# Scan of a state-space layer: state on both partition halves, and another order of work in a slot

## The chip, the cores and the metric

One Trainium2 chip, 8 cores, the same program on each; the cores share no data in this stage. The metric is the device time of the slowest core in microseconds (us). The kernel before took 2347.31 us (median of 3 runs, 2338.15 to 2354.11).

## The reference

Four layers run on 8192 rows of 128 channels: graph attention, a Mamba-2 block, a dense graph product, and a mixture of experts. The change lies in the Mamba-2 block, which every core computes in full (L = 8192, chunks of 128 rows, 4 heads of 64 channels, state of 64):

```python
zxbcdt = x @ W_in
z, xBC, dt = jnp.split(zxbcdt, [D_INNER, D_INNER + CONV_DIM], axis=-1)
...
xBC = jax.nn.silu(conv)
xh, Bmat, Cmat = jnp.split(xBC, [D_INNER, D_INNER + D_STATE], axis=-1)
...
xdt = xh * dtc[..., None]
Y_diag = jnp.einsum('bcln,bcsn,bhcls,bcshp->bclhp', Cc, Bc, Lmat, xdt)
decay_states = jnp.exp(A_cum[..., -1:] - A_cum)
states = jnp.einsum('bcln,bhcl,bclhp->bchpn', Bc, decay_states, xdt)
chunk_decay = jnp.exp(A_cum[..., -1])

def step(h, inp):
    s, d = inp
    return (h * d[..., None, None] + s, h)
_, prevs = jax.lax.scan(step, jnp.zeros_like(states[:, 0]), (jnp.moveaxis(states, 1, 0), jnp.moveaxis(chunk_decay, 2, 0)))
prevs = jnp.moveaxis(prevs, 0, 1)
Y_off = jnp.einsum('bcln,bchpn,bhcl->bclhp', Cc, prevs, jnp.exp(A_cum))
Y = (Y_diag + Y_off + xh * D[:, None]).reshape(Bsz, L, D_INNER)
Y = Y * jax.nn.silu(z)
Y = Y * jax.lax.rsqrt(jnp.mean(Y * Y, axis=-1, keepdims=True) + EPS) * norm_w
out = Y @ W_out
return out @ W_lin + b_lin
```

## The kernel before

The scan walks 64 slots, one for each chunk of 128 rows; 4 slots make a block of 512 rows, in which the projections, the convolution taps, the gates and the elementwise products of y are done, spread over the slots. In slot q, TensorE turns the rows of chunk q+1, projects the output of a chunk of two blocks ago, multiplies the groups (C by B) of chunk q+1, works out y of chunk q, projects later channels, and gathers chunk q's share of the state. VectorE masks the group product, makes the mixing matrix and the decayed columns of C, adds the state (`hs`), and has the taps, gates and silus of the block between. GpSimd scales the rows and decays the state; ScalarE does copies, exponentials and tanh. The state and the group product share one PSUM bank, `ps_v`, so the group product of chunk q+1 waits until VectorE has read the state sum of chunk q-1. The state of a head lies on one half of the partitions and zeros on the other (`hs` has 256 columns), which is why `xrow` holds B twice with zeros between.

Of the kernel before, what the change touches and what calls it, by code (L numbers as in the profile page):

```python
# [16 lines left out]
ALU = mybir.AluOpType  # L17
ACT = mybir.ActivationFunctionType
# [3 lines left out]
P = 128  # L22
# [837 lines left out]
def mamba_layer(nc, x, att_d, cum_d, square, w_zdt, w_xbc, conv_w, conv_b, dt_bias, a_log, d_skip, norm_w, w_out_t, w_lin,  # L860
# [7 lines left out]
    with keep:  # L868
# [13 lines left out]
        decay = k.sb("decay", [P, 2, NT, HM])  # L882
# [10 lines left out]
        hs = k.sb("hs", [P, 2, DI])  # L893
# [137 lines left out]
        with ExitStack() as ctx:  # L1031
# [62 lines left out]
            with nc.Block() as block:  # L1094
# [47 lines left out]
                def _(act):  # L1142
# [53 lines left out]
                    for i in range(2):  # L1196
                        nc.scalar.activation(decay[:, i, :, :], sums_at(1 + i)
                                             .rearrange("p (t h) -> p t h", h=HM), ACT.Exp).then_inc(exps, 1)
# [133 lines left out]
        with ExitStack() as ctx:  # L1332
# [5 lines left out]
            xrow = s.sb("xrow", [P, 2, DI + 3 * S])  # L1338
            xdt = s.sb("xdt", [P, 2, DI])
            xdec = s.sb("xdec", [P, 2, DI])  # L1340
            hd = s.sb("hd", [P, DI])
            zt = s.sb("zt", [P, BLK])
            zs = s.sb("zs", [P, 2, BLK])
# [15 lines left out]
            def b_places(q):  # L1359

                return xrow[:, q % 2, DI:].rearrange("p (k s) -> p k s", k=3)[:, 0::2, :]
# [18 lines left out]
            with nc.Block() as block:  # L1380
                @block.sync
                def _(sp):
                    load_decays(sp, 1)
                    for i in range(2, NT):
                        load_gaps(sp, i)
                        load_decays(sp, i)
                        if i % TB == 1 and i > TB:
                            double_columns(sp, i // TB)

                @block.gpsimd  # L1390
                def _(pool):
                    def per_head(v):
                        return v.unsqueeze(2).to_broadcast([P, HM, PM])

                    def scale_rows(i):

                        p = i % 2
                        pool.wait_ge(sem["xrow_ready"], i + 1)
                        if i >= 2:

                            pool.wait_ge(sem["y_ps"], i - 1)
                        nc.gpsimd.tensor_tensor(heads(xdt[:, p, :]), heads(xrow[:, p, 0:DI]), per_head(dt[:, i, :]),
                                                ALU.mult).then_inc(sem["xdt_ready"], 1)
                        pool.wait_ge(sem["xdt_ready"], i + 1)
                        nc.gpsimd.tensor_tensor(heads(xdec[:, p, :]), heads(xdt[:, p, :]),
                                                per_head(decay[:, 0, i, :]), ALU.mult).then_inc(sem["xdec_ready"], 1)

                    nc.gpsimd.memset(xrow[:, :, DI + S:DI + 2 * S], 0.0).then_inc(sem["cleared"], 1)
                    scale_rows(0)
                    for q in range(NT - 1):  # L1410

                        if q > 0:
                            pool.wait_ge(sem["hs_ready"], q)
                        nc.gpsimd.tensor_tensor(heads(hd[:, :]), heads(hs[:, q % 2, :]), per_head(decay[:, 1, q, :]),  # L1414
                                                ALU.mult).then_inc(sem["hd_ready"], 1)
                        scale_rows(q + 1)

                @block.scalar
                def _(act):
# [16 lines left out]
                    def take_rows(i):  # L1436
                        act.wait_ge(sem["x_ps"], i + 1)
                        out_landed(act, i - 1)
                        if i >= 2:

                            act.wait_ge(sem["st_ps"], i - 1)
                        nc.scalar.activation(xrow[:, i % 2, 0:DI], ps_a[:, 0:DI], ACT.Copy)
                        nc.scalar.activation(b_places(i), ps_a[:, DI:DI + S].unsqueeze(1).to_broadcast([P, 2, S]),
                                             ACT.Copy).then_inc(sem["xrow_ready"], 1)
# [79 lines left out]
                def _(dve):  # L1524
# [26 lines left out]
                    def add_state(q):  # L1551
                        dve.wait_ge(sem["st_ps"], q + 1)
                        dve.wait_ge(sem["hd_ready"], q + 1)
                        nc.vector.tensor_tensor(hs[:, 1 - q % 2, :], hd[:, :], ps_v[:, STATE_AT:STATE_AT + DI],  # L1554
                                                ALU.add).then_inc(sem["hs_ready"], 1)
# [11 lines left out]
                    def apply_gate(m, g):  # L1567
                        dve.wait_ge(sem["skipped"], 2 * m + g + 1)
                        dve.wait_ge(sem["zs_ready"], 2 * m + g + 1)
                        yy = y[:, m % 2, g, :]  # L1570
                        nc.vector.tensor_tensor(yy, yy, zs[:, g, :], ALU.mult).then_inc(sem["y_ready"], 1)

                    def make_gate(n, g):
                        dve.wait_ge(sem["zt_done"], 2 * n + g + 1)
                        if n > 0:
                            dve.wait_ge(sem["y_ready"], 2 * (n - 1) + g + 1)
                        nc.vector.scalar_tensor_tensor(out=zs[:, g, :], in0=zt[:, :], scalar=1.0,  # L1577
# [10 lines left out]
                    for q in range(NT):  # L1588
                        n, r, _ = place(q)
                        taps = [step for m, g in due(q, 1) for step in convolve(dve, m, g)]  # L1590

                        def tap():
                            if taps:
                                taps.pop(0)()

                        if q > 0:
                            add_state(q - 1)
                        if n >= 1 and r >= 2:
                            apply_gate(n - 1, r - 2)
                        tap()  # L1600
                        if q + 1 < NT:
                            mask_products(q + 1)
                        for m, g in z_due(q - 1):
                            make_gate(m, g)
# [5 lines left out]
                        while taps:  # L1610
                            tap()
                        for g, lag in SILU_LAG:
                            for m, f in due(q, lag):
                                if f == g:
                                    silu(dve, m, g)
# [14 lines left out]
                def _(pe):  # L1630
# [13 lines left out]
                    def gather_state(q):  # L1644
                        if q == 0:
                            pe.wait_ge(sem["cleared"], 3)
# [3 lines left out]
                        by_pair = xdec[:, q % 2, :].rearrange("p (j k d) -> p j k d", j=2, k=2)  # L1650
                        to = ps_v[:, STATE_AT:STATE_AT + DI].rearrange("p (j k d) -> p j k d", j=2, k=2)
                        for k in range(2):
                            op = nc.tensor.matmul(to[:, :, k, :], xrow[:, q % 2, DI + k * S:DI + k * S + P],  # L1653
                                                  by_pair[:, :, k, :], start=True, stop=True)
# [14 lines left out]
                    def work_out(q):  # L1669
# [20 lines left out]
                        for pair in range(2):  # L1690
                            op = nc.tensor.matmul(ps_y[:, n % 2, pair, cols], hs[:, p, pair * P:(pair + 1) * P],
                                                  cd[:, p, pair, :], start=False, stop=True, skip_group_check=True)
# [36 lines left out]
                    for q in range(NT):  # L1729
                        n, r, _ = place(q)  # L1730
                        if q + 1 < NT:
                            turn_columns(q + 1)
                        if n >= 2:
# [7 lines left out]
                        if q + 1 < NT:  # L1741
                            multiply_groups(q + 1)
# [493 lines left out]
```

## Time and profile before

| | before |
|---|---|
| time, median of 3 (us) | 2347.31 |
| the profiled execution's own time (us) | 2340.63 |
| its span, slowest core (us) | 2338.9 |
| spans of the 8 cores (us) | 2322.1 to 2338.9 |
| TensorE busy, whole span | 89% |
| VectorE busy, whole span | 89% |
| ScalarE busy, whole span | 80% |
| GpSimd busy, whole span | 10% |

The span is the time from the first to the last instruction of a core. The busy shares are averages over the four layers, which have different limits. These are the busy tenths of 40 equal slices of the span, 58.5 us each, and the clock granted to TensorE in tenths; the scan runs from about 1703 to 2070 us, slices 30 to 36:

```profile
PE   4099999999999999999999999993778999979999
DVE  6899999999999999999999999996878888875266
ACT  4399999999999999999999999982667777742122
POOL 0000000100010010001001000100334444410000
PEclk8599999999999999999999999996579989889999
```

### The profile page before, as it was taken

To read this page: it belongs to the slowest core of one execution; us is meant where nothing else is said; L and a number is where in the kernel's file an instruction comes from. 1 tells how busy PE (TensorE), PEld (TensorE's weight loads), DVE (VectorE), ACT (ScalarE), POOL (GpSimd) and SP (SyncE) were. 2 spreads that over 40 slices of the span, in tenths; PEclk is the share of its full clock that TensorE was granted. 3 is DMA by queue.
4 is the path that set the end of the run, shared out by engine and by line. 5 is a ranking of instruction groups with operands and counts; after the bars stand their busy time and mean duration, and the time that the engine had idled before them with its cause. 6 is when DMAs were issued, how large, how long until landed. Compare 5 with 4: busy or idle time off the path is not lost. (4 is left out here: it accounts for less than half of the span.)

```text
span 2338.9 us, 64792 instructions; the slowest of 8 cores (2322.1 to 2338.9 us)
## 1 busy us (share of the span) xinstructions
PE 2093.1 (89%) x27857; PEld 1864.3 (80%) x27857; DVE 2088.0 (89%) x3021; ACT 1865.4 (80%) x2506; POOL 239.4 (10%) x280
## 2 busy tenths in 40 slices
PE   4099999999999999999999999993778999979999
PEld 4099999999999999999999999993646666644465
DVE  6899999999999999999999999996878888875266
ACT  4399999999999999999999999982667777742122
POOL 0000000100010010001001000100334444410000
PEclk8599999999999999999999999996579989889999
DMA  8676665665755656656666566304122322249500
GB/s 257 180 184 174 205 200 195 207 185 199 212 180 202 210 184 206 199 200 187 202 206 194 188 212 200 109 2 136 46 75 83 82 77 83 83 157 315 189 5 5
DMA packets 156633, 375.03 MB, mean 160 GB/s; under 512 B 16741, under 2 KB 60517, under 8 KB 155066
## 3 DMA queue, kind: packets, MB, share of 16 engines
q1 hardware_dynamic: 152922, 369.10, 51.1%
q8 instruction: 219, 3.59, 0.6%
q10 hardware_dynamic: 3424, 1.79, 0.5%
q14 instruction: 68, 0.56, 0.1%
HBM read 361.52 MB, written 5.11 MB: 157 GB/s over the span
## 5 line engine op out<-in xcount | busy, mean ns | idle before, releaser
L697 ACT ACTIVATE att_side<-gat_left,gat_right 128x1024 fp8e4<-128x1024 f32 x1320 | 1385.8, 1137 | 40.8 <-DVE att_sel L791 39.7
L811 PE MATMUL att_ps_v<-gat_vals,att_sel 128*128 128x132 f16 x16384 | 1134.4, 221 | 105.5 <-DVE att_sel L791 92.2
L811 PEld LDWEIGHTS att_ps_v<-gat_vals,att_sel 128*128 128x128 fp8e4 x16384 | 1000.0, 97 | 117.2 <-DVE att_sel L791 104.1
L819 PE MATMUL att_ps_v<-gat_vals,gat_mask 128*128 128x132 f16 x8192 | 697.0, 220 | 0.0
L791 DVE TENSOR_TENSOR att_sel<-att_side,gat_mask 128x1024 uint32<-128x1024 uint32 x512 | 627.0, 1228 | 12.8 <-issue 3.3
L819 PEld LDWEIGHTS att_ps_v<-gat_vals,gat_mask 128*128 128x128 fp8e4 x8192 | 536.3, 96 | 0.0
L775 DVE TENSOR_SCALAR att_side<-gat_left,att_neg_right 128x1024 uint8<-128x1024 f32 x728 | 524.7, 755 | 0.0
L150 DVE TENSOR_SCALAR gat_mask<-gat_adjr 128x2048 uint8<-128x2048 f32 (+1 forms) x273 | 317.7, 1164 | 23.1 <-DMA gat_adjr<-in_adj_w_dram 14.5
L141 POOL TENSOR_TENSOR gat_adjr<-gat_adjr,gat_ident 128x128 f32<-128x128 f32 x64 | 57.7, 906 | 1433.8 <-DMA gat_adjr<-in_adj_w_dram 1433.6
L1007 DVE SCALAR_TENSOR_TENSOR ssm_cv<-ssm_raw,ssm_cw,ssm_cv 128x512 f32<-128x512 f32 x144 | 120.2, 836 | 3.9 <-ACT ssm_raw L994 1.5
L1947 ACT ACTIVATE gnn_th<-gnn_ps_h 128x512 f32<-128x512 f32 (+1 forms) x48 | 28.6, 596 | 96.9 <-PE gnn_ps_h L2152 94.2
L1427 ACT ACTIVATE scan_ex<-ssm_crow,ssm_cum 128x128 f32<-128x128 f32 x256 | 82.1, 412 | 3.1 <-PEq L1094 3.1
L2087 DVE SCALAR_TENSOR_TENSOR gnn_pa<-gnn_th,gnn_ps_h 128x512 f32<-128x512 f32 (+1 forms) x48 | 32.9, 686 | 56.2 <-ACT gnn_th L1947 56.0
L1653 PEld LDWEIGHTS scan_ps_v<-scan_xdec,scan_xrow 128*128 128x128 f32 x252 | 45.6, 227 | 39.1 <-issue 36.9
L1414 POOL TENSOR_TENSOR scan_hd<-ssm_hs,ssm_decay 128x256 f32<-128x256 f32 x63 | 58.5, 928 | 168.1 <-DVE ssm_hs L1554 168.1
L2168 PEld LDWEIGHTS gnn_ps_y<-gnn_w,gnn_hh 128*128 128x128 f32 (+1 forms) x384 | 49.8, 191 | 28.3 <-DVE gnn_hh L2091 15.2
L2139 PE MATMUL gnn_ps_h<-gnn_adjr,rows_yo 128*128 128x512 f32 x128 | 58.0, 616 | 15.3 <-DMA gnn_adjr<-in_adj_own_dram 14.2
L1641 PE MATMUL scan_ps_v<-ssm_cc,ssm_bc 64*128 64x128 f32 x128 | 32.3, 334 | 41.9 <-DVE ssm_hs L1554 21.8
L2139 PEld LDWEIGHTS gnn_ps_h<-gnn_adjr,rows_yo 128*128 128x128 f32 x128 | 25.1, 198 | 47.5 <-issue 47.5
L1027 PE MATMUL ssm_ps_r<-ssm_ut,ssm_wx 128*128 128x512 f32 x96 | 60.0, 715 | 0.6 <-DVE scan_zs L1577 0.6
L1641 PEld LDWEIGHTS scan_ps_v<-ssm_cc,ssm_bc 64*128 64x128 f32 x128 | 20.1, 196 | 49.4 <-DVE ssm_hs L1554 26.4
L2139 PE MATMUL gnn_ps_b<-gnn_adjr,rows_yo 128*128 128x512 f32 x128 | 55.7, 593 | 0.0
(296 smaller groups left out, 2069.0 us busy)
## 6 DMA issues: line engine op xcount, KB each, us to landing
gat_adjr<-in_adj_w_dram SPq DMA_DIRECT2D x512, 512.0 KB, 5.1
gnn_adjr<-in_adj_own_dram SPq DMA_DIRECT2D x16, 2048.0 KB, 14.8
ssm_crow<-cum_d SPq DMA_DIRECT2D x64, 256.0 KB, 3.4
gat_left<-left_t SPq DMA_DIRECT2D x120, 128.0 KB, 6.2
ssm_erow<-cum_d SPq DMA_DIRECT2D x128, 64.0 KB, 2.6
gat_mask<-in_x_dram SPq DMA_DIRECT2D x4, 1024.0 KB, 11.6
att_d<-att_att SPq DMA_DIRECT2D x8, 512.0 KB, 5.8
rows_xr<-in_x_dram SPq DMA_DIRECT2D x4, 1024.0 KB, 12.1
```

Of the source, the lines that this page charges most:

```text
L141: self.nc.gpsimd.tensor_tensor(diag, diag, ident, ALU.add).then_inc(self.diag_done, 1)
L150: self.nc.vector.tensor_scalar(mask.rearrange("p t i -> p (t i)"), self.adjr[:, u:u + tiles, :].rearrange("p t i -> p (t i)"), 0.0, float( ...
L697: op = nc.scalar.activation(side[:, step % SIDE_RING, hh, j % ST, :], left[:, run % 2, hh, :], ACT.Sigmoid, bias=right[:, t, h:h + 1], sca ...
L775: nc.vector.tensor_scalar(side[:, step % SIDE_RING, hh, j % ST, :].bitcast(U8), left[:, run % 2, hh, :], neg_right[:, t, h:h + 1], float(ONE),
L791: nc.vector.tensor_tensor(sel32[:, step % SEL_RING], side32[:, step % SIDE_RING], rows.unsqueeze(1).to_broadcast([P, HP, ST * WB // 4]), A ...
L811: nc.tensor.matmul(ps[:, b, hh * HC:(hh + 1) * HC], sel[:, step % SEL_RING, hh, i, b * P:(b + 1) * P].bitcast(F8), vals[:, k * ST + i, pai ...
L819: return nc.tensor.matmul(ps[:, b, 0:COLS].rearrange("p (h x) -> p h x", h=HP)[:, :, HC // 2:HC], masks.place(mask, w * NT + t).squeeze(1) ...
L1007: op = nc.vector.scalar_tensor_tensor(out=cv[:, g, :], in0=raw[:, n % 2, g, j:j + BLK], scalar=cw[:, channels(g), j:j + 1], in1=cv[:, g, : ...
L1027: nc.tensor.matmul(ps_r[:, bank_of("conv", n, g), :], wx[:, channels(g) * P:(channels(g) + 1) * P], ut[:, n * BLK:(n + 1) * BLK], start=Tr ...
L1414: nc.gpsimd.tensor_tensor(heads(hd[:, :]), heads(hs[:, q % 2, :]), per_head(decay[:, 1, q, :]), ALU.mult).then_inc(sem["hd_ready"], 1)
L1427: op = nc.scalar.activation(ex[:, i % 2, h, :], crow[:, i % CROW_RING, h * P:(h + 1) * P], ACT.Relu, bias=cum[:, i * HM + h:i * HM + h + 1 ...
L2139: op = nc.tensor.matmul(bank(b), hid[:, j, :], adjr[:, u, j % SWEEP_TILES, :], start=(j == 0), stop=(j == NT - 1), skip_group_check=True)
```

## The change

The state of two heads is laid over the two partition halves, so `hs`, `hd` and the state's part of `ps_v` have 128 columns in place of 256; the state's matmuls write one half of the partitions each, and the products of the state with C are four of 64 rows by 64 columns in place of two of 128 by 128. `decay` is split into `decay` and `whole` (by halves). B is copied once into `xrow`. TensorE multiplies the groups right behind the turned columns. The doubled columns of C are fetched one turn of the loop earlier. The gates `zs` have two buffers by block parity. VectorE adds the state at the end of its slot's main work instead of at the start of the next slot, and the gate products of y move to the end of the slots.

```diff
--- before.py
+++ after.py
@@ -879,7 +879,8 @@
         upto = k.sb("upto", [P, P])
         dt = k.sb("dt", [P, NT, HM])
         cum = k.sb("cum", [P, NT * HM])
-        decay = k.sb("decay", [P, 2, NT, HM])
+        decay = k.sb("decay", [P, NT, HM])
+        whole = k.sb("whole", [P, NT, 2])
         crow = k.sb("crow", [P, CROW_RING, HM * P])
         erow = k.sb("erow", [P, EROW_RING, 2, P])
         HALO = TAPS - 1
@@ -890,7 +891,7 @@
         xs = k.sb("xs", [P, 2, 2, BLK])
         bc = k.sb("bc", [P, 2, BLK])
         cc = k.sb("cc", [P, 2, BLK])
-        hs = k.sb("hs", [P, 2, DI])
+        hs = k.sb("hs", [P, 2, 2 * PM])
         ps_r = k.ps("r", [P, 2, BLK])
         names = ("raw_ps raw_ready conv_done tanh_done xs_ready exp_done g_ps x_ps "
                  "gap_ready gm_ready mx_ready cd_ready xrow_ready xdt_ready xdec_ready y_ps st_ps hd_ready hs_ready "
@@ -1193,9 +1194,13 @@
                         act.dma_start(cum_d[v, :, :].rearrange("(s r) l -> r s l", s=2), cumt[:, v, :, :]
                                       ).then_inc((cum_out, exp_out)[v], 16)
                     act.wait_ge(sums_ps, 3)
-                    for i in range(2):
-                        nc.scalar.activation(decay[:, i, :, :], sums_at(1 + i)
-                                             .rearrange("p (t h) -> p t h", h=HM), ACT.Exp).then_inc(exps, 1)
+                    nc.scalar.activation(decay[:, :, :], sums_at(1).rearrange("p (t h) -> p t h", h=HM),
+                                         ACT.Exp).then_inc(exps, 1)
+                    for half in range(2):
+                        rows = slice(half * S, (half + 1) * S)
+                        nc.scalar.activation(whole[rows, :, :], sums_at(2)[rows, :]
+                                             .rearrange("p (t j k) -> p t j k", j=2, k=2)[:, :, :, half],
+                                             ACT.Exp).then_inc(exps, 1)
                     for g in range(1, G):
                         tanh(act, 0, g)
 
@@ -1335,12 +1340,12 @@
             gm = s.sb("gm", [P, 2, P])
             mx = s.sb("mx", [P, 2, HM, P])
             cd = s.sb("cd", [P, 2, 2, P])
-            xrow = s.sb("xrow", [P, 2, DI + 3 * S])
+            xrow = s.sb("xrow", [P, 2, DI + S])
             xdt = s.sb("xdt", [P, 2, DI])
             xdec = s.sb("xdec", [P, 2, DI])
-            hd = s.sb("hd", [P, DI])
+            hd = s.sb("hd", [P, 2 * PM])
             zt = s.sb("zt", [P, BLK])
-            zs = s.sb("zs", [P, 2, BLK])
+            zs = s.sb("zs", [P, 2, 2, BLK])
             y = s.sb("y", [P, 2, 2, BLK])
             sq = s.sb("sq", [P, 2, BLK])
 
@@ -1356,9 +1361,8 @@
             def heads(v):
                 return v.rearrange("p (h d) -> p h d", h=HM)
 
-            def b_places(q):
-
-                return xrow[:, q % 2, DI:].rearrange("p (k s) -> p k s", k=3)[:, 0::2, :]
+            def by_pair(v):
+                return v.rearrange("p (j d) -> p j d", j=2)
 
             def place(q):
 
@@ -1384,7 +1388,7 @@
                     for i in range(2, NT):
                         load_gaps(sp, i)
                         load_decays(sp, i)
-                        if i % TB == 1 and i > TB:
+                        if i % TB == 0:
                             double_columns(sp, i // TB)
 
                 @block.gpsimd
@@ -1403,16 +1407,15 @@
                                                 ALU.mult).then_inc(sem["xdt_ready"], 1)
                         pool.wait_ge(sem["xdt_ready"], i + 1)
                         nc.gpsimd.tensor_tensor(heads(xdec[:, p, :]), heads(xdt[:, p, :]),
-                                                per_head(decay[:, 0, i, :]), ALU.mult).then_inc(sem["xdec_ready"], 1)
-
-                    nc.gpsimd.memset(xrow[:, :, DI + S:DI + 2 * S], 0.0).then_inc(sem["cleared"], 1)
+                                                per_head(decay[:, i, :]), ALU.mult).then_inc(sem["xdec_ready"], 1)
+
                     scale_rows(0)
                     for q in range(NT - 1):
 
                         if q > 0:
                             pool.wait_ge(sem["hs_ready"], q)
-                        nc.gpsimd.tensor_tensor(heads(hd[:, :]), heads(hs[:, q % 2, :]), per_head(decay[:, 1, q, :]),
-                                                ALU.mult).then_inc(sem["hd_ready"], 1)
+                        nc.gpsimd.tensor_tensor(by_pair(hd[:, :]), by_pair(hs[:, q % 2, :]),
+                                                whole[:, q, :].unsqueeze(2).to_broadcast([P, 2, PM]), ALU.mult).then_inc(sem["hd_ready"], 1)
                         scale_rows(q + 1)
 
                 @block.scalar
@@ -1439,8 +1442,7 @@
                         if i >= 2:
 
                             act.wait_ge(sem["st_ps"], i - 1)
-                        nc.scalar.activation(xrow[:, i % 2, 0:DI], ps_a[:, 0:DI], ACT.Copy)
-                        nc.scalar.activation(b_places(i), ps_a[:, DI:DI + S].unsqueeze(1).to_broadcast([P, 2, S]),
+                        nc.scalar.activation(xrow[:, i % 2, :], ps_a[:, 0:DI + S],
                                              ACT.Copy).then_inc(sem["xrow_ready"], 1)
 
                     def take_gate(n, g):
@@ -1551,7 +1553,7 @@
                     def add_state(q):
                         dve.wait_ge(sem["st_ps"], q + 1)
                         dve.wait_ge(sem["hd_ready"], q + 1)
-                        nc.vector.tensor_tensor(hs[:, 1 - q % 2, :], hd[:, :], ps_v[:, STATE_AT:STATE_AT + DI],
+                        nc.vector.tensor_tensor(hs[:, 1 - q % 2, :], hd[:, :], ps_v[:, STATE_AT:STATE_AT + 2 * PM],
                                                 ALU.add).then_inc(sem["hs_ready"], 1)
 
                     def add_skip(m, g):
@@ -1568,13 +1570,14 @@
                         dve.wait_ge(sem["skipped"], 2 * m + g + 1)
                         dve.wait_ge(sem["zs_ready"], 2 * m + g + 1)
                         yy = y[:, m % 2, g, :]
-                        nc.vector.tensor_tensor(yy, yy, zs[:, g, :], ALU.mult).then_inc(sem["y_ready"], 1)
+                        nc.vector.tensor_tensor(yy, yy, zs[:, m % 2, g, :], ALU.mult).then_inc(sem["y_ready"], 1)
 
                     def make_gate(n, g):
                         dve.wait_ge(sem["zt_done"], 2 * n + g + 1)
-                        if n > 0:
-                            dve.wait_ge(sem["y_ready"], 2 * (n - 1) + g + 1)
-                        nc.vector.scalar_tensor_tensor(out=zs[:, g, :], in0=zt[:, :], scalar=1.0,
+                        if n >= 2:
+
+                            dve.wait_ge(sem["y_ready"], 2 * (n - 2) + g + 1)
+                        nc.vector.scalar_tensor_tensor(out=zs[:, n % 2, g, :], in0=zt[:, :], scalar=1.0,
                                                        in1=ps_r[:, bank_of("z", n, g), :], op0=ALU.add,
                                                        op1=ALU.mult).then_inc(sem["zs_ready"], 1)
 
@@ -1588,31 +1591,30 @@
                     for q in range(NT):
                         n, r, _ = place(q)
                         taps = [step for m, g in due(q, 1) for step in convolve(dve, m, g)]
-
-                        def tap():
-                            if taps:
-                                taps.pop(0)()
-
-                        if q > 0:
-                            add_state(q - 1)
-                        if n >= 1 and r >= 2:
-                            apply_gate(n - 1, r - 2)
-                        tap()
+                        silus = [(m, g) for g, lag in SILU_LAG for m, f in due(q, lag) if f == g]
+                        for m, g in z_due(q - 1):
+                            make_gate(m, g)
                         if q + 1 < NT:
                             mask_products(q + 1)
-                        for m, g in z_due(q - 1):
-                            make_gate(m, g)
+                        if r == 2:
+                            for m, g in silus:
+                                silu(dve, m, g)
                         if q + 1 < NT:
                             make_mixing(q + 1)
                             decay_columns(q + 1)
                         if n >= 1 and r < 2:
                             add_skip(n - 1, r)
-                        while taps:
-                            tap()
-                        for g, lag in SILU_LAG:
-                            for m, f in due(q, lag):
-                                if f == g:
-                                    silu(dve, m, g)
+                        if r == 3 and taps:
+                            taps.pop(0)()
+                        if q + 1 < NT:
+                            add_state(q)
+                        for step in taps:
+                            step()
+                        if n >= 1 and r >= 2:
+                            apply_gate(n - 1, r - 2)
+                        if r != 2:
+                            for m, g in silus:
+                                silu(dve, m, g)
                     for g in range(2):
                         add_skip(NB - 1, g)
                         apply_gate(NB - 1, g)
@@ -1642,16 +1644,13 @@
                                          stop=True).then_inc(sem["g_ps"], 1)
 
                     def gather_state(q):
-                        if q == 0:
-                            pe.wait_ge(sem["cleared"], 3)
                         pe.wait_ge(sem["xdec_ready"], q + 1)
                         if q + 1 < NT:
                             pe.wait_ge(sem["gm_ready"], q + 2)
-                        by_pair = xdec[:, q % 2, :].rearrange("p (j k d) -> p j k d", j=2, k=2)
-                        to = ps_v[:, STATE_AT:STATE_AT + DI].rearrange("p (j k d) -> p j k d", j=2, k=2)
+                        rows = xdec[:, q % 2, :].rearrange("p (j k d) -> p j k d", j=2, k=2)
                         for k in range(2):
-                            op = nc.tensor.matmul(to[:, :, k, :], xrow[:, q % 2, DI + k * S:DI + k * S + P],
-                                                  by_pair[:, :, k, :], start=True, stop=True)
+                            op = nc.tensor.matmul(ps_v[k * S:(k + 1) * S, STATE_AT:STATE_AT + 2 * PM],
+                                                  xrow[:, q % 2, DI:DI + S], rows[:, :, k, :], start=True, stop=True)
                         op.then_inc(sem["st_ps"], 1)
 
                     def turn_columns(i):
@@ -1688,8 +1687,11 @@
                         if q > 0:
                             pe.wait_ge(sem["hs_ready"], q)
                         for pair in range(2):
-                            op = nc.tensor.matmul(ps_y[:, n % 2, pair, cols], hs[:, p, pair * P:(pair + 1) * P],
-                                                  cd[:, p, pair, :], start=False, stop=True, skip_group_check=True)
+                            for k in range(2):
+                                half = slice(k * S, (k + 1) * S)
+                                op = nc.tensor.matmul(ps_y[half, n % 2, pair, cols], hs[half, p, pair * PM:(pair + 1) * PM],
+                                                      cd[half, p, pair, :], start=False, stop=True,
+                                                      skip_group_check=True)
                         op.then_inc(sem["y_ps"], 1)
 
                     def project_z(n, g):
@@ -1730,6 +1732,7 @@
                         n, r, _ = place(q)
                         if q + 1 < NT:
                             turn_columns(q + 1)
+                            multiply_groups(q + 1)
                         if n >= 2:
                             if q + 1 == NT:
                                 pe.wait_ge(sem["xrow_ready"], NT)
@@ -1738,8 +1741,6 @@
                             project_out(n - 2, r, ps_a[:, OUT_AT:OUT_AT + C])
                             if r in SUMS_AT:
                                 sum_squares(n - 2, SUMS_AT.index(r))
-                        if q + 1 < NT:
-                            multiply_groups(q + 1)
                         work_out(q)
                         for kind, m, g in projected_in(q):
                             (project_z if kind == "z" else lambda m, g: project(pe, m, g))(m, g)
```

## Rows read from the trace of the kernel before

**Rows 1.** The tile `hs`: count, min/median/max ns, first and last start.

```profile
L1554 DVE TENSOR_TENSOR ssm_hs<-scan_hd,scan_ps_v x63: 405/416/422, 1709.7 to 2063.1; 128x256 f32<-128x256 f32 x63
```

**Rows 2.** Busy us by engine in the scan, and TensorE's granted clock.

```profile
core 4: us, PE busy (x) PEld busy (x) DVE busy (x) ACT busy (x) POOL busy (x), PEclk, DMA share, GB/s
...
1706.00:2062.00 356.00, 317.49 (x1886) 226.41 (x1886) 309.83 (x517) 265.45 (x751) 155.48 (x188) 0.89 0.28 79
```

**Rows 3.** Groups, 1640 to 2010 us: busy us, mean ns, idle before and its releasers.

```profile
L1414 POOL TENSOR_TENSOR scan_hd<-ssm_hs,ssm_decay 128x256 f32<-128x256 f32 x53 | 49.1, 927 | 145.3 <-DVE ssm_hs L1554 145.3
...
L1691 PE MATMUL scan_ps_y<-scan_cd,ssm_hs 128*128 128x128 f32 x212 | 42.9, 332 | 0.0
...
L1653 PE MATMUL scan_ps_v<-scan_xdec,scan_xrow 128*128 128x128 f32 x212 | 37.3, 305 | 0.6 <-DVE scan_gm L1527 0.6
...
L1641 PE MATMUL scan_ps_v<-ssm_cc,ssm_bc 64*128 64x128 f32 x108 | 27.5, 337 | 38.0 <-DVE ssm_hs L1554 20.1 <-DMA ssm_cc<-ssm_bc 11.4 <-PEq L1094 6.2
...
L1554 DVE TENSOR_TENSOR ssm_hs<-scan_hd,scan_ps_v 128x256 f32<-128x256 f32 x52 | 21.7, 417 | 13.2 <-PE scan_ps_v L1653 13.2
...
L1527 DVE TENSOR_TENSOR scan_gm<-scan_ps_v,ssm_upto 128x128 f32<-128x128 f32 x54 | 15.6, 289 | 22.5 <-PE scan_ps_v L1641 22.1
```

## The prediction

> The change acts in the scan alone: 64 slots of 5.7 us each [rows 1]. No single engine fills a slot. In 356 us of the scan TensorE is busy for 317.5, VectorE for 309.8, ScalarE for 265.5 [rows 2], so the pace is set by a loop that passes between TensorE and VectorE. TensorE's gap lies almost wholly before the group product (L1641): 38.0 us of idling, of which 20.1 ended with the state sum of VectorE and 11.4 with the doubled columns [rows 3]. VectorE in turn idles 22.5 us for that product and 13.2 us for the state's matmuls [rows 3].
>
> The change loosens both ends. The product comes before the output projection, the state sum before the last taps and gate, and the doubled columns are fetched a slot earlier. TensorE has 38.5 us of idle time in the stage [rows 2]; I estimate that about 25 us go. The state's matmuls (305 ns a pass, four passes a slot) should pair up on column halves, and the state sum, 417 ns for 256 columns, should come near the 289 ns that 128 columns of the mask product take [rows 3]: 0.13 us a slot on VectorE and some 0.15 us on TensorE, together worth about 8 us. GpSimd's 927 ns decay of the state halves too, off the path. Against it, VectorE now waits for the state's matmuls with taps queued behind: I give back 5 us. Sum: 25 + 8 - 5 = 28 us, from 2347 to 2319 us. VectorE, at 302 us of needed work, forbids much over 50 us.
>
> The strongest way to no gain or a loss: the eight quarter-size matmuls that replace the four passes of L1691 (332 ns each) don't overlap, adding 0.4 us a slot to TensorE, and VectorE stalls at the state sum for about as long as it did for the product; then the time is about 2355 us.
>
> I predict 2319 us, 2298 to 2343; chances 0.58 for faster by over 1%, 0.37 within 1%, 0.05 slower by over 1%.

## The result, and the profile after

The change made the kernel slower.

| | before | after |
|---|---|---|
| time, median of 18 runs each (us) | 2348.93 | 2371.06 |
| ratio, with its 95% interval | | 1.0099 (1.0083 to 1.0114) |
| the profiled execution's span, slowest core (us) | 2338.9 | 2365.0 |
| spans of the 8 cores (us) | 2322.1 to 2338.9 | 2353.5 to 2365.0 |
| scan: first to last state sum, mean of the 8 cores (us) | 354.0 | 382.0 |
| TensorE busy in it (us) | 314.8 | 342.1 |
| TensorE idle in it (us) | 39.2 | 39.9 |
| VectorE idle in it (us) | 47.3 | 102.0 |
| mean granted TensorE clock in it | 0.897 | 0.846 |
| time at the lower clock in it (us) | 72.7 | 117.5 |

The ratio leaves out executions in which one die ran slower than the other. The last six rows are each core's stretch between the start of its first and of its last state sum, with the busy time and clock of that stretch, averaged over eight cores. A mean granted clock of 1 is 2.4 GHz and one of 0.5 is 1.2 GHz, so the time at the lower clock is the length times (1 - clock) times 2; each core's clock is read to two decimals, which makes these times good to about 1 us. The scan alone grew by 28 us. The whole kernel grew by 22.

The same slices and engines of the page after (busy tenths of 40 equal slices, then the granted clock). The scan lies in slices 30 to 36:

```profile
PE   5099999999999999999999999993789889879999
DVE  6899999999999999999999999987787766765266
ACT  4399999999999999999999999864576666643122
...
PEclk8599999999999999999999999995698878879999
```

TensorE looks as busy as before, VectorE is a tenth or two less busy, and in slices 31 to 36 the clock stands at 7 or 8 where it stood at 8 or 9.

The tile view of the state `hs` after, which answers to [rows 1], with the granted clock and busy time that answer to [rows 2], on the slowest core:

```profile
L1556 DVE TENSOR_TENSOR ssm_hs<-scan_hd,scan_ps_v x63: 272/287/290, 1707.6 to 2089.2; 128x128 f32<-128x128 f32 x63
```

```profile
core 1: us, PE busy (x) PEld busy (x) DVE busy (x) ACT busy (x) POOL busy (x), PEclk, DMA share, GB/s
...
1710.00:2088.00 378.00, 338.23 (x2108) 201.88 (x2107) 277.67 (x511) 254.61 (x678) 133.37 (x184) 0.85 0.27 74
```

The sum of the state did fall, from 416 to 287 ns, yet a slot now takes (2089.2 - 1707.6) / 62 = 6.2 us against 5.7.

The groups of 1640 to 2010 us after, which answer to [rows 3] (busy us, mean ns of one, idle time before them and what ended it). The row of L1704, the output projection, had no idle time before:

```profile
L1692 PE MATMUL scan_ps_y<-scan_cd,ssm_hs 64*64 64x128 f32 x400 | 40.8, 334 | 0.0
L1417 POOL TENSOR_TENSOR scan_hd<-ssm_hs,ssm_whole 128x128 f32<-128x128 f32 x50 | 40.5, 810 | 79.3 <-DVE ssm_hs L1556 79.3
L1704 PE MATMUL scan_ps_a<-ssm_wc,scan_y 128*128 128x128 f32 x168 | 33.1, 325 | 15.4 <-DVE scan_y L1573 15.4
...
L1643 PE MATMUL scan_ps_v<-ssm_cc,ssm_bc 64*128 64x128 f32 x102 | 25.1, 328 | 12.6 <-DVE ssm_hs L1556 6.4 <-PEq L1095 6.2
...
L1652 PE MATMUL scan_ps_v<-scan_xdec,scan_xrow 128*64 128x128 f32 x196 | 24.2, 330 | 0.0
...
L1529 DVE TENSOR_TENSOR scan_gm<-scan_ps_v,ssm_upto 128x128 f32<-128x128 f32 x51 | 14.4, 281 | 2.4 <-PE scan_ps_v L1643 2.4
L1556 DVE TENSOR_TENSOR ssm_hs<-scan_hd,scan_ps_v 128x128 f32<-128x128 f32 x49 | 13.9, 284 | 74.3 <-PE scan_ps_v L1652 74.2
```

The waits around the group product went as they were meant to: TensorE's idle time before it fell from 38.0 to 12.6 us, the wait for the doubled columns left the row, and VectorE's before the mask product fell from 22.5 to 2.4 us. Two others came. VectorE stands 74.3 us before the state sum (13.2 before), and TensorE waits 15.4 us for y.

One block's start on the slowest core after, from the timeline (start us, duration, engine, line; idle time before in brackets), VectorE and the passes of TensorE that matter:

```profile
1865.65 0.44 PE L1652 MATMUL scan_ps_v<-scan_xdec,scan_xrow 128*64 128x128 f32 x4
...
1866.14 0.29 DVE L1556 TENSOR_TENSOR ssm_hs<-scan_hd,scan_ps_v 128x128 f32<-128x128 f32 x1 [1.48 <-PE scan_ps_v L1652]
...
1866.34 1.55 DVE L1008 SCALAR_TENSOR_TENSOR ssm_cv<-ssm_raw,ssm_cw,ssm_cv 128x512 f32<-128x512 f32 x2
...
1866.51 0.46 PE L1643 MATMUL scan_ps_v<-ssm_cc,ssm_bc 64*128 64x128 f32 x2
...
1867.82 0.68 DVE L1573 TENSOR_TENSOR scan_y<-scan_y,scan_zs 128x512 f32<-128x512 f32 x1
...
1868.55 1.01 PE L1704 MATMUL scan_ps_a<-ssm_wc,scan_y 128*128 128x128 f32 x4 [1.58 <-DVE scan_y L1573]
```

The same stretch by microseconds (the first number after the length is TensorE's busy time, the third from the end its granted clock):

```profile
1867.00:1868.00 1.00, 0.00 (x0) 0.00 (x0) 0.96 (x3) 0.96 (x4) 0.35 (x1) 1.00 0.41 150
1868.00:1869.00 1.00, 0.45 (x3) 0.45 (x4) 0.97 (x3) 0.56 (x1) 0.00 (x0) 0.91 0.17 51
1869.00:1870.00 1.00, 1.00 (x9) 0.78 (x10) 1.00 (x3) 0.35 (x2) 0.00 (x0) 0.50 0.00 0
1870.00:1871.00 1.00, 1.00 (x10) 0.67 (x8) 0.42 (x1) 1.00 (x5) 0.76 (x2) 0.50 0.00 0
1871.00:1872.00 1.00, 1.00 (x9) 0.67 (x6) 0.00 (x0) 0.97 (x4) 0.47 (x1) 0.50 0.26 78
```

VectorE waits 1.48 us for the state's matmuls and only then has two taps and the gate product of y. TensorE, done with the group product at 1867.0, stands 1.58 us until that y is there, and as it starts again its clock falls from 1.0 to 0.50, and each pass takes up to twice its time.

Waits for y are not the only ones behind which the clock falls. Half a block later TensorE waits for `xs`, the channels of the next chunk after VectorE's silu, and for the state sum:

```profile
1884.18 0.44 PE L1664 MATMUL scan_ps_a<-ssm_ident,ssm_xs 128*128 128x128 f32 x2 [0.55 <-DVE ssm_xs L1023]
...
1885.31 0.48 PE L1643 MATMUL scan_ps_v<-ssm_cc,ssm_bc 64*128 64x128 f32 x2 [0.50 <-DVE ssm_hs L1556]
```

```profile
1884.00:1885.00 1.00, 0.64 (x3) 0.34 (x3) 1.00 (x4) 1.00 (x3) 0.00 (x0) 1.00 0.61 184
1885.00:1886.00 1.00, 0.69 (x4) 0.57 (x5) 1.00 (x4) 0.56 (x3) 0.66 (x1) 0.94 0.20 66
1886.00:1887.00 1.00, 1.00 (x7) 1.00 (x6) 0.96 (x3) 0.00 (x0) 0.12 (x1) 0.50 0.16 48
```

On the eight cores together the clock fell 164 times in the scan: 78 times right behind a wait for y and 83 times right behind a wait for `xs`. The stretches that began behind y make 34 us a core, those behind `xs` 82 us; 20 of the 104 waits for y came while the clock was already low. TensorE's waits for `xs` were 1.6 us before and are 9.0 us now.

### The profile page after: what moved, and what is told of

It reads as the page before. It is cut to its first block and busy times, and to the rows that moved or that the text cites. A ratio compares the mean times of both kernels' runs of the same rounds, so it can differ in the third digit from the quotient of the medians.

```text
span 2365.0 us, 65238 instructions; the slowest of 8 cores (2353.5 to 2365.0 us)
## 1 busy us (share of the span) xinstructions
PE 2120.0 (90%) x28113; PEld 1845.6 (78%) x28113; DVE 2060.1 (87%) x3021; ACT 1857.3 (79%) x2443; POOL 217.7 (9%) x279
## 5 line engine op out<-in xcount | busy, mean ns | idle before, releaser
L150 DVE TENSOR_SCALAR gat_mask<-gat_adjr 128x2048 uint8<-128x2048 f32 (+1 forms) x273 | 317.8, 1165 | 19.4 <-DMA gat_adjr<-in_adj_w_dram 14.8
L1008 DVE SCALAR_TENSOR_TENSOR ssm_cv<-ssm_raw,ssm_cw,ssm_cv 128x512 f32<-128x512 f32 x144 | 113.7, 790 | 3.6 <-ACT ssm_raw L995 0.7
L1556 DVE TENSOR_TENSOR ssm_hs<-scan_hd,scan_ps_v 128x128 f32<-128x128 f32 x63 | 17.9, 284 | 96.3 <-PE scan_ps_v L1652 96.3
L1028 PE MATMUL ssm_ps_r<-ssm_ut,ssm_wx 128*128 128x512 f32 x96 | 73.8, 863 | 3.3 <-DVE scan_zs L1580 2.1
L1000 ACT ACTIVATE ssm_th<-ssm_cv 128x512 f32<-128x512 f32 x48 | 30.1, 630 | 55.2 <-DVE ssm_cv L1008 55.1
L1445 ACT ACTIVATE scan_xrow<-scan_ps_a 128x320 f32<-128x320 f32 x64 | 27.5, 429 | 49.5 <-PE scan_ps_a L1715 33.3
L1704 PE MATMUL scan_ps_a<-ssm_wc,scan_y 128*128 128x128 f32 x224 | 44.2, 325 | 18.6 <-DVE scan_y L1573 18.6
L1652 PEld LDWEIGHTS scan_ps_v<-scan_xdec,scan_xrow 128*64 128x64 f32 x252 | 13.9, 150 | 59.2 <-issue 54.7
```

What stands on the lines that cost most here:

```text
L150: self.nc.vector.tensor_scalar(mask.rearrange("p t i -> p (t i)"), self.adjr[:, u:u + tiles, :].rearrange("p t i -> p (t i)"), 0.0, float( ...
L1008: op = nc.vector.scalar_tensor_tensor(out=cv[:, g, :], in0=raw[:, n % 2, g, j:j + BLK], scalar=cw[:, channels(g), j:j + 1], in1=cv[:, g, : ...
L1028: nc.tensor.matmul(ps_r[:, bank_of("conv", n, g), :], wx[:, channels(g) * P:(channels(g) + 1) * P], ut[:, n * BLK:(n + 1) * BLK], start=Tr ...
```

## The experiments

The first four ran beside each other, the last two in a second batch. Each ratio is to the kernel before in runs of the same batch. The scan columns are made as in the table above, from each kernel's profiled execution; one row is of six cores, for a reason given with that run.

| kernel | ratio (interval) | scan (us) | TensorE idle (us) | at the lower clock (us) |
|---|---|---|---|---|
| before | 1 | 354.0 | 39.2 | 72.7 |
| after | 1.0099 (1.0083 to 1.0114) | 382.0 | 39.9 | 117.5 |
| layout alone | 1.0094 (1.0044 to 1.0144) | 369.1 | 38.8 | 88.7 |
| all but the layout | 1.0189 (1.0139 to 1.0239) | 395.1 | 56.6 | 113.9 |
| after, gate product ahead of the state sum (six cores) | 1.0002 (0.9964 to 1.0040) | 348.9 | 29.9 | 65 |
| after, VectorE's order of before | 0.9950 (0.9904 to 0.9996) | 336.7 | 31.1 | 38.8 |
| the same, gate product at the slot's end | 1.0023 (0.9991 to 1.0055) | 352.6 | 40.4 | 54.7 |
| after, wait filled with matmuls | 0.9985 (0.9937 to 1.0034) | 358.1 | 21.5 | 52.0 |

### The layout of the state alone

The kernel before with this part of the diff, and the smaller `hs`, `hd`, `xrow` and `whole` that go with it:

```diff
-                            op = nc.tensor.matmul(to[:, :, k, :], xrow[:, q % 2, DI + k * S:DI + k * S + P],
-                                                  by_pair[:, :, k, :], start=True, stop=True)
+                            op = nc.tensor.matmul(ps_v[k * S:(k + 1) * S, STATE_AT:STATE_AT + 2 * PM],
+                                                  xrow[:, q % 2, DI:DI + S], rows[:, :, k, :], start=True, stop=True)
...
-                            op = nc.tensor.matmul(ps_y[:, n % 2, pair, cols], hs[:, p, pair * P:(pair + 1) * P],
-                                                  cd[:, p, pair, :], start=False, stop=True, skip_group_check=True)
+                            for k in range(2):
+                                half = slice(k * S, (k + 1) * S)
+                                op = nc.tensor.matmul(ps_y[half, n % 2, pair, cols], hs[half, p, pair * PM:(pair + 1) * PM],
+                                                      cd[half, p, pair, :], start=False, stop=True,
+                                                      skip_group_check=True)
```

> Two theories for the 23 us lost. ORDER: VectorE waits at the state sum for the state's matmuls (86.7 us against 14.8 before) with the taps and the gate products of y queued behind, so TensorE waits for y at the start of a block (18.6 us) and passes go by at the lower clock. LAYOUT: the 64x64 and 128x64 matmuls stand for more changes of tile shape and less of the array at work, and so for more time at the lower clock (0.85 against 0.89). This kernel is the one before with the layout of the state alone. ORDER expects 2330 to 2348 us, granted clock in the scan about 0.89, since the matmuls and the sum only shrink. LAYOUT expects 2365 us or more and a clock of about 0.85.

Measured: 1.0094, a scan of 369.1 us, 15.1 us more than before, at a clock of 0.880. ORDER missed here. LAYOUT has the time, but not the clock of 0.85: the layout costs time by itself, with TensorE idle no more than before (38.8 against 39.2 us). Two slots at the full clock show one part of it. TensorE's timeline in a slot of the kernel before, from the state's products to the output projection:

```profile
1806.13 0.71 PE L1691 MATMUL scan_ps_y<-scan_cd,ssm_hs 128*128 128x128 f32 x4
1806.68 1.02 PE L1697 MATMUL ssm_ps_r<-ssm_ut,ssm_wz 128*128 128x512 f32 x2
1807.54 0.61 PE L1653 MATMUL scan_ps_v<-scan_xdec,scan_xrow 128*128 128x128 f32 x4
1807.99 0.38 PE L1665 MATMUL scan_ps_a<-ssm_ident,ssm_xs 128*128 128x128 f32 x2
1808.30 0.27 PE L1666 MATMUL scan_ps_a<-ssm_ident,ssm_bc 64*128 64x64 f32 x1
1808.50 0.71 PE L1702 MATMUL scan_ps_a<-ssm_wc,scan_y 128*128 128x128 f32 x4
```

and the same slot's work with the layout alone:

```profile
1819.70 0.65 PE L1692 MATMUL scan_ps_y<-scan_cd,ssm_hs 64*64 64x128 f32 x8
1820.29 1.13 PE L1699 MATMUL ssm_ps_r<-ssm_ut,ssm_wz 128*128 128x512 f32 x2
1821.34 0.44 PE L1652 MATMUL scan_ps_v<-scan_xdec,scan_xrow 128*64 128x128 f32 x4
1821.71 0.44 PE L1664 MATMUL scan_ps_a<-ssm_ident,ssm_xs 128*128 128x128 f32 x2
1822.08 0.27 PE L1665 MATMUL scan_ps_a<-ssm_ident,ssm_bc 64*128 64x64 f32 x1
1822.28 0.71 PE L1704 MATMUL scan_ps_a<-ssm_wc,scan_y 128*128 128x128 f32 x4
```

From the state's products to the output projection it was 2.37 us and is 2.58. The eight small passes do overlap (0.59 us to the next group, against 0.55). The gather itself is shorter (0.37 against 0.45), but it no longer follows the projection's second pass at once: 1.05 us after the projection's start in place of 0.86, and the turn behind it takes 0.37 in place of 0.31. Over all cores and slots the medians of these steps are 0.86 and 1.06, 0.45 and 0.37, 0.32 and 0.37, 0.55 and 0.59. The sum is 0.21 us a slot, at most 13 us in 63 slots. Where a second projection follows the first, with tiles of 128*128 as well, the step between the two grew from 0.86 to 0.96 us; so about half of the 0.20 us comes behind the 64*64 passes and half ahead of the 128*64 ones. Both are places where the tile shape now changes. By the Trainium skill, "TensorEngine Tiling (Array Packing)", Key Properties, a change of tiling mode (not of the tile alone) drains TensorE; the steps above agree.

This is not the whole of the 15.1 us, and the parts don't simply add. The scan also spent 16.0 us more at the lower clock, worth 8.0 us, and its length less half the time at the lower clock grew by only 7 us (from 318 to 325). VectorE's mask product waited 42.4 us for the group product, against 28.0 before. That the tile shapes cost time is argued from the steps; no run changed them alone.

### All of the change but the layout

The changed kernel with the parts above taken back.

> The changed kernel with the old layout of the state (256 columns, zeros on the other half, B copied twice) and everything else of the change: the order of TensorE and VectorE, the two gate buffers, the earlier fetch of the doubled columns. ORDER expects 2365 to 2385 us, with VectorE still waiting for some 80 us at the state sum. LAYOUT expects 2325 to 2345 us, that is, the loss gone.

Measured: 1.0189, a median of 2388 us, a little beyond what ORDER gave; a scan of 395.1 us, 41.1 us more than before, with 89.7 us of VectorE waiting at the state sum and 22.9 us of TensorE waiting for y (means of the eight cores). The loss sits in the order first (TensorE's and VectorE's are both changed here); the layout is not needed for it. In this order the layout even gains 13 us (382.0 against 395.1); that it does so because the shorter gather and sum lie on the loop that now sets the pace is argued, not shown.

### The gate product ahead of the state sum

```diff
+                        if n >= 1 and r >= 2:
+                            apply_gate(n - 1, r - 2)
                         if q + 1 < NT:
                             add_state(q)
                         for step in taps:
                             step()
-                        if n >= 1 and r >= 2:
-                            apply_gate(n - 1, r - 2)
```

> The changed kernel with one step moved: VectorE has the gate product of y (slots 2 and 3 of a block) right ahead of the state sum in place of behind the taps. It then falls into time in which VectorE only waited for the state's matmuls. ORDER, in the form that the late gate product starves TensorE's output projection, expects TensorE's 18.6 us of waiting for y to go, and some of the time at the lower clock with it: 2338 to 2355 us. If the waiting at the state sum with the taps behind is what costs, the wait for y goes and the time stays at 2362 us or more. LAYOUT expects 2360 us or more as well.

Measured: 1.0002, a median of 2349.31 us, within the 2338 to 2355 of ORDER. In the profiled execution cores 0 and 1 had a granted clock of 0.81, between the two levels, for about 120 us of the scan, and took 369 us for it; no other scan of this document shows that level. One row of core 0 (the granted clock is third from the end):

```profile
1722.00:1724.00 2.00, 2.00 (x12) 0.79 (x10) 1.97 (x4) 0.76 (x2) 0.00 (x0) 0.81 0.14 41
```

The other six cores took 344.5 to 350.3 us, 348.9 on average (354.0 with the two), and they are compared here. The one move took 33.1 us from the scan (382.0 to 348.9), more than the 28.0 that the change had added. TensorE's idle time fell by 10.0 us and the time at the lower clock by some 52 us, worth 26. The two groups of 1640 to 2010 us on the slowest core:

```profile
L1704 PE MATMUL scan_ps_a<-ssm_wc,scan_y 128*128 128x128 f32 x176 | 33.9, 319 | 0.0
...
L1556 DVE TENSOR_TENSOR ssm_hs<-scan_hd,scan_ps_v 128x128 f32<-128x128 f32 x51 | 14.5, 284 | 42.0 <-PE scan_ps_v L1652 41.9
```

The wait for y is gone. Much of VectorE's waiting is still there, since the taps are behind the sum as before this move.

### VectorE's whole order as it was before

The changed kernel with this taken back in VectorE's loop (the first lines of a slot; the rest as in the kernel before):

```diff
+                        if q > 0:
+                            add_state(q - 1)
+                        if n >= 1 and r >= 2:
+                            apply_gate(n - 1, r - 2)
+                        tap()
...
-                        if q + 1 < NT:
-                            add_state(q)
-                        for step in taps:
-                            step()
-                        if n >= 1 and r >= 2:
-                            apply_gate(n - 1, r - 2)
```

> The changed kernel with the whole order of VectorE's slot as it was before (the state sum of the slot before first, then the gate product, a tap, the mask product, and so on); layout, TensorE's order, the two gate buffers and the earlier fetch stay as changed. ORDER expects 2345 us or less, and VectorE's wait at the state sum back near 15 us. LAYOUT expects 2365 us or more. If TensorE's new order alone is the cause (the group product ahead of the output projection, waiting for a state sum), the time is 2355 us or more with TensorE idle before the group product.

Measured: 0.9950, a scan of 336.7 us: 45.3 us less than with the change, 17.3 us less than before. TensorE's new order, the earlier fetch and the second gate buffer are thus no cause of the loss: against the layout alone (369.1 us) they bring 32.4 us. Of these, TensorE's idle time is only 7.7 us (38.8 to 31.1); the time at the lower clock fell by 49.9 us, worth 25. The runs that the ratio counts average 2334.9 us, under the 2345 of ORDER and far under the 2365 of LAYOUT. The groups of 1640 to 2010 us on the slowest core, and its busy times and clock (third from the end) in the scan:

```profile
L1644 PE MATMUL scan_ps_v<-ssm_cc,ssm_bc 64*128 64x128 f32 x116 | 27.8, 320 | 34.7 <-DVE ssm_hs L1556 28.2 <-PEq L1095 6.4
...
L1529 DVE TENSOR_TENSOR scan_gm<-scan_ps_v,ssm_upto 128x128 f32<-128x128 f32 x58 | 16.6, 286 | 3.1 <-PE scan_ps_v L1644 3.1
L1556 DVE TENSOR_TENSOR ssm_hs<-scan_hd,scan_ps_v 128x128 f32<-128x128 f32 x56 | 15.8, 282 | 10.2 <-PE scan_ps_v L1653 10.1
```

```profile
1710.00:2062.00 352.00, 312.72 (x2204) 193.14 (x2203) 308.66 (x545) 257.65 (x686) 140.46 (x187) 0.94 0.39 82
```

### The gate product alone late, in the old order

The kernel of the last section with one step moved:

```diff
-                        if n >= 1 and r >= 2:
-                            apply_gate(n - 1, r - 2)
                         tap()
...
                         while taps:
                             tap()
+                        if n >= 1 and r >= 2:
+                            apply_gate(n - 1, r - 2)
```

> The kernel in which VectorE's whole order was put back (scan 337 us from the first to the last state sum, mean of the eight cores, against 354 before and 382 with the change) with one step moved again: the gate product of y (slots 2 and 3 of a block) from right behind the state sum to the end of the slot. Theory GATE: its late place alone is the main cause, since y of a block is then ready only after TensorE has come to the output projection of slot 0; expected are waits of TensorE for y of 12 us or more, a lower granted clock (0.90 or less against 0.94), and a scan of 350 to 370 us, in all some 20 us more than without the move. Theory SUM: the state sum ahead of the taps is what costs, and the gate product matters only together with it; then the scan stays within 337 to 345 us.

Measured: 1.0023, a scan of 352.6 us, 15.9 us more than without the move; the clock 0.923 against 0.943, with 15.9 us more at the lower clock, worth 8.0 us. The scan is within the 350 to 370 us of the theory GATE. The clock fell, but not to 0.90, and the place was another: TensorE never waited for y here. In this order the state sum follows the late gate product on VectorE, so the delay came out a step earlier, as a wait of the mask product for the group product (12.4 us against 2.2) and, on TensorE, of the group product for the sum (34.7 against 31.2) and of the turned columns for `xs` (6.6 against 0.7). A late gate product thus costs time also where it doesn't starve the output projection. On the whole kernel the intervals of the two ratios just overlap (1.0023 from 0.9991, 0.9950 to 0.9996); the scans of the single cores stand apart, 349.5 to 354.5 us against 332.5 to 340.7.

### The wait filled

```diff
+                        if r == 1 and n >= 2:
+                            for _ in range(3):
+                                nc.tensor.matmul(ps_v[:, 2 * P:4 * P], wx[:, 0:P], ut[:, 0:2 * P], start=True, stop=True)
                         nc.tensor.matmul(ps_v[:, 0:P], bc[0:S, u, cols], cc[0:S, u, cols], start=True,
```

> The changed kernel with work added: in slot 0 of a block TensorE multiplies three 128 by 256 products that nobody reads, ahead of the group product, in the stretch in which it otherwise comes to wait for y (1.5 us, 13 to 14 times). At the full clock they take about 1.3 us each time, 18 us in all. Theory CLOCK: most of the 28 us that the scan grew by is TensorE at the lower clock (117 us at it against 73 before, so 22 us of work time), and the clock falls in the wake of that idle stretch; with the stretch filled the time at the lower clock falls by 20 us or more, and the scan is shorter than with the change, 360 to 375 us, though work was added. Theory WAIT: the waiting itself is the loss and the clock only follows the work there is; then the scan is 382 us or more.

Measured: 0.9985, a scan of 358.1 us, 23.9 us less than with the change although work was added. The time at the lower clock fell from 117.5 to 52.0 us (65.5 us, worth 32.8). The added passes took 24.2 us a core, where 18 were expected. The groups of 1640 to 2010 us on the slowest core:

```profile
L1707 PE MATMUL scan_ps_a<-ssm_wc,scan_y 128*128 128x128 f32 x176 | 31.6, 303 | 0.1
...
L1645 PE MATMUL scan_ps_v<-ssm_ut,ssm_wx 128*128 128x256 f32 x72 | 21.5, 440 | 0.1
...
L1556 DVE TENSOR_TENSOR ssm_hs<-scan_hd,scan_ps_v 128x128 f32<-128x128 f32 x52 | 14.8, 284 | 55.3 <-PE scan_ps_v L1655 55.3
```

VectorE's order is that of the change, and it still waits at the sum. But the output projection follows at once, and the useless passes cost less than the clock they keep. The theory CLOCK holds, with a scan 2 us under its range. The idle stretch does most of its harm through the clock that falls behind it. More time at the lower clock went than had begun right behind the waits for y (34 us): what had begun behind the waits for `xs` fell too, from 82 to 37 us. With the change, 20 low stretches ran on into the next wait for y; whether their end explains all of this is open.

## Why the prediction was wrong

The prediction was 2319 us, 28 us less than before, with 0.58 for faster by over 1%. Measured were 22 us more.

**The main cause.** VectorE's new order in a slot: the state sum stands at its end, waiting for the state's matmuls, and the convolution taps and the gate product of y stand behind that wait. With VectorE's order put back and the rest of the change kept, the scan took 336.7 us in place of 382.0, and the kernel was at 0.9950 of the time before in place of 1.0099. The larger part is the gate product: moved ahead of the state sum, alone, it took 33.1 of those 45.3 us back (a scan of 348.9 us, on the six cores whose clock kept to the two levels), and the kernel stood at 1.0002. Put late alone in the old order it cost 15.9 us. With the change TensorE needs that y for the first output projection of the next block. It stood for it for 18.5 us in the scan, and behind 78 of 104 such waits (eight cores) its clock fell from 2.4 to 1.2 GHz. It fell as often, 83 times, behind TensorE's waits for `xs`, the channels that VectorE's silu makes, which rose from 1.6 to 9.0 us. The time at the lower clock in the scan rose from 72.7 to 117.5 us.

In the prediction's own terms, the scan gained 32.4 us where 25 were forecast, lost 15.1 where 8 were to be gained, and lost 45.3 where 5 were given back: 28.0 us more in place of 28 less. That the two 28s are alike is chance.

Point by point:

- *The pace is set by a loop between TensorE and VectorE; 25 us of TensorE's idle time go.* The direction held, the way did not. With the group product moved up, the doubled columns fetched earlier and the gates in two buffers, and VectorE left in its old order, the mask product's wait for the group product fell from 28.0 to 2.2 us and the wait for the doubled columns from 15.3 to 0 (means of the cores). These parts brought 32.4 us (scan of 369.1 with the layout alone, 336.7 with them too). But TensorE's idle time fell by 7.7 us only, as its wait for the state sum grew from 22.7 to 31.2 us; most of the gain, 25 us, was less time at the lower clock, which the forecast had no term for. That 32.4 came near 25 is in good part luck.
- *VectorE waits for the state's matmuls with taps queued behind, for which 5 us were given back.* This is the step that failed. The wait at the state sum rose from 14.8 to 96.2 us, and the new order of VectorE cost 45.3 us. The prediction saw the wait and gave it 5 us without a working. It didn't follow what stood behind the wait to the engine that needed it: the gate product of y, which TensorE wants first thing in the next block.
- *The sum was made of waits and durations at one speed.* It had no term for the clock. TensorE's idle time in the scan hardly changed (39.2 and 39.9 us), while its busy time rose by 27.3 us. At the lower clock it spent 117.5 us in place of 72.7; a microsecond there does half a microsecond's work, so this is 22.4 of the 28.0 us. With the wait for y filled by 42 useless products the time at the lower clock fell to 52.0 us and the scan to 358.1. By the Trainium skill, "TensorE: Matmul & The Clock Gate", Part 1 on the HAM clock gate, the low clock is the default and sustained activity releases it; the traces agree, as the clock stood at 1.0 through a wait of 1.58 us at a block's start, at 0.91 in the microsecond in which TensorE began again and at 0.50 in the next.
- *The new layout of the state is worth 8 us.* Alone it cost 15.1 us of scan and 0.94% of the kernel. VectorE's sum did fall by 0.13 us as said. TensorE's share had the wrong sign: at the full clock its path from the state's products to the output projection is 0.21 us longer a slot, at most 13 us in 63 slots, where 0.15 us less was forecast. The longer steps are those at which the tile shape now changes; that the change of shape is their cause is argued, not shown. The layout alone also brought 16.0 us more at the lower clock, worth 8.0.
- *The strongest way to a loss: the quarter-size matmuls don't overlap, and VectorE stalls at the state sum; 2355 us.* Its first half was wrong: the eight passes took 0.59 us to the next group against 0.55 for the four of before. Its second half was the cause, and the measured 2371 us lies beyond this price too.

What stays open: VectorE's order cost 45.3 us and the gate product's place 33.1 of them. That the other 12.2 are the taps and silus behind the state sum fits two waits. Tanh waited 46.6 us for the taps on the slowest core, and 2.2 with VectorE's order put back. TensorE waited 9.0 us for `xs` with the change, 8.2 with the gate product moved ahead, and 0.7 with VectorE's whole order put back. But this part had no run of its own. Nor was it tried whether the group product's new place, the earlier fetch or the second gate buffer brings most of the 32.4 us.

## What to carry to other kernels

When an operation that waits moves in an in-order engine's program, list what comes behind it and who needs each of those first; idle time on the waiting engine is free only if nothing behind the wait is wanted elsewhere. Work that is ready goes ahead of the wait: here one gate product moved ahead of the wait was worth 33 us of the scan. And price a wait of TensorE with its clock: compare the granted clock and the busy time of the stage, as equal idle time on both sides hid a loss of 22 us. And when tiles get smaller, look at the steps to the groups before and behind them: here the passes got shorter and the path around them longer.

## What was not expected of the hardware

- Useless matmuls made the changed kernel faster (0.9985 of the time before in place of 1.0099). In each of 14 blocks three 128 by 256 products in the stretch before a wait took TensorE's time at 1.2 GHz from 117.5 to 52.0 us and the scan from 382.0 to 358.1 us.
- The scan's length follows the clock closely: length less half the time at the lower clock is 318 us before, 323 after, 325 with the layout alone, 317 with VectorE's order put back, 325 with the gate product late in that order, 316 with the gate product ahead, though the lengths run from 337 to 382 us. It is 332 with the added matmuls, which are 24 us of work, and 338 with all but the layout, where TensorE idled most.
- One move on VectorE changed how long TensorE ran at 1.2 GHz by some 52 us (117.5 to 65), and its idle time by 10.
- Halving a product's stationary columns (128*128 to 128*64, two side by side) made its passes shorter (0.45 to 0.37 us to the next group) and the sequence around it longer (0.20 us more from the projection's start to the gather).
- GpSimd's product with 128 columns in place of 256 took 810 ns in place of 927 on average, far from half. Its fastest cases did fall, from 608 to 393 ns.
